# Attention plan from a list scheduler with modelled bank times; maxima banks 2 to 3, score banks 3 to 2

## What was changed

The ring of score banks (RING) goes from 3 to 2, and the banks of the maxima from 2 to 3; PSUM's eight banks stay fully used. The plan is no longer made by one sorted list of fillers with fixed places. The fillers stand in three queues: projections and the chosen keys' output; the inversion and the mix; the maxima. A class `Clocks` keeps an estimated time of TensorE, ScalarE and VectorE and of the banks of psM and psG while the plan is being made. After every main step an item at the head of a queue is taken once its place has come and its bank is free by these clocks, or if it is more than PATIENCE (0.05 of a head) late, or if the head ends. The clocks have no wait for the banks of the scores. The places themselves change too: the maxima of a head end at 0.7 instead of 0.8 of the head before it (0.78 instead of 0.85 in the last head), and the turned maxima come at 0.86 instead of 0.88.

```diff
@@ -1135,8 +1135,9 @@
 MAXIMA = ([(k, i, c) for i in range(GT) for k in (LATENT_KEYS, WINDOW_KEYS) for c in range((i * P) // BANK + 1)]
           + [(CHOSEN_KEYS, 0, 0)])
 NM = len(MAXIMA)
-RING = 3
-MAX_SPAN, ROW_AT = ((0.0, 0.8), (0.0, 0.8), (0.0, 0.8), (0.14, 0.85)), 0.88
+RING, MAX_BANKS = 2, 3
+PATIENCE = 0.05
+MAX_SPAN, ROW_AT = ((0.0, 0.7), (0.0, 0.7), (0.0, 0.7), (0.14, 0.78)), 0.86
 JOBS_SPAN = (0.16, 2.72)
 CHOSEN_OUT_AT, CHOSEN_LAST_AT = 0.09, 0.84
 SR = 3 * HG * GT
@@ -1189,30 +1190,106 @@
     return items + [join for _, join in joins]
 
 
+class Clocks:
+
+
+    def __init__(self):
+        self.pe = self.act = self.dve = self.bank = 0.0
+        self.reduced, self.values = [], False
+
+    def room(self, item):
+
+        if item[0] == "MAX":
+            return len(self.reduced) < MAX_BANKS or self.reduced[-MAX_BANKS] <= self.pe
+        if item[0] in ("G", "MAXROW"):
+            return self.bank <= self.pe
+        return True
+
+    def product(self, us, values=False):
+
+        self.pe += us + (0.15 if values != self.values else 0.0)
+        self.values = values
+
+    def on_act(self, us):
+
+        self.act = max(self.act, self.pe + 0.16) + us
+
+    def on_dve(self, us, at=None):
+
+        self.dve = max(self.dve, self.pe + 0.16 if at is None else at + 0.1) + us
+
+    def step(self, item, columns=0):
+
+        kind = item[0]
+        if kind == "S":
+            self.product(columns / 2400, item[2] == CHOSEN_KEYS)
+            self.on_act(0.16 + 0.00085 * columns / 3)
+        elif kind == "PV":
+            self.product(columns / 2400, True)
+        elif kind == "OUT":
+            self.on_dve(1.2)
+        elif kind == "MAX":
+            key, i, c = MAXIMA[item[2]]
+            w = BANK if key == CHOSEN_KEYS else min((i + 1) * P - c * BANK, BANK)
+            if len(self.reduced) >= MAX_BANKS:
+                self.pe = max(self.pe, self.reduced[-MAX_BANKS])
+            self.product(w / 2400)
+            self.on_dve(0.27 + 0.00095 * w)
+            self.reduced.append(self.dve + 0.1)
+        elif kind == "MERGE":
+            self.on_dve(0.2)
+        elif kind == "INVERT":
+            self.on_dve(1.3)
+        elif kind == "MAXROW":
+            self.product(0.3)
+            self.on_act(0.3)
+            self.bank = self.act + 0.1
+        elif kind == "G":
+            self.pe = max(self.pe, self.bank)
+            wide = item[1:3] in (("v", WINDOW_KEYS), ("plain", "w"), ("turn", "w"))
+            self.product(0.9 if item[1] == "chosen_o" else 1.28 if wide else 0.64)
+            if item[1] != "turn":
+                self.on_act(0.6)
+                self.bank = self.act + 0.1
+            if by_dve(item):
+                self.on_dve(1.4 if item[1] == "turn" else 0.7, self.pe + 0.06 if item[1] == "turn" else self.act)
+                self.bank = self.dve + 0.1
+        elif kind == "JOIN":
+            self.on_act(1.05)
+
+
 def group_plan():
 
-    fill = spread(with_ropes(PROJECT, 1), *JOBS_SPAN)
-    fill += [(0.45, ("INVERT",)), (0.9, ("MIX",))]
+    queues = [spread(with_ropes(PROJECT, 1), *JOBS_SPAN), [(0.45, ("INVERT",)), (0.9, ("MIX",))], []]
     for j in range(HG):
         nxt = (j + 1) % HG
         start, end = MAX_SPAN[j]
-        fill += spread([("MAX", nxt, n) for n in range(NM)], j + start, j + end)
-        fill += [(j + end, ("MERGE", nxt)), (j + ROW_AT, ("MAXROW", nxt))]
+        queues[2] += spread([("MAX", nxt, n) for n in range(NM)], j + start, j + end)
+        queues[2] += [(j + end, ("MERGE", nxt)), (j + ROW_AT, ("MAXROW", nxt))]
         if j:
-            fill += [(j + CHOSEN_OUT_AT, ("G", "chosen_o", j - 1))]
-    fill += [(HG - 1 + CHOSEN_LAST_AT, ("G", "chosen_o", HG - 1))]
-    fill.sort(key=lambda f: f[0])
-    plan = []
+            queues[0].append((j + CHOSEN_OUT_AT, ("G", "chosen_o", j - 1)))
+    queues[0].append((HG - 1 + CHOSEN_LAST_AT, ("G", "chosen_o", HG - 1)))
+    queues[0].sort(key=lambda f: f[0])
+    plan, clocks = [], Clocks()
     for j in range(HG):
         main = main_steps(j)
         total = sum(w for _, w in main)
         at = 0
         for step, w in main:
             plan.append(step)
+            clocks.step(step, w)
             at += w
-            while fill and fill[0][0] <= j + at / total and fill[0][0] < j + 1:
-                plan.append(fill.pop(0)[1])
-    assert not fill
+            here, last = min(j + at / total, j + 1 - 1e-6), step[0] == "OUT"
+            more = True
+            while more:
+                more = False
+                for queue in queues:
+                    if queue and queue[0][0] <= here and (clocks.room(queue[0][1]) or last or queue[0][0] + PATIENCE < here):
+                        item = queue.pop(0)[1]
+                        plan.append(item)
+                        clocks.step(item)
+                        more = True
+    assert not any(queues)
     return plan
 
 
@@ -1292,7 +1369,7 @@
         sums = sb("sums", [SR, P])
         zero, half = sb("zero", [P, 1]), sb("half", [P, HB])
         psS, psO = pb("psS", [P, RING, BANK]), pb("psO", [P, T])
-        psM, psG = pb("psM", [P, 2, BANK]), pb("psG", [P, BANK])
+        psM, psG = pb("psM", [P, MAX_BANKS, BANK]), pb("psG", [P, BANK])
 
         const_in, ones_set, w_in, gates_in = sem("const_in"), sem("ones_set"), sem("w_in"), sem("gates_in")
         g_mm, g_act, g_dve = sem("g_mm"), sem("g_act"), sem("g_dve")
@@ -1614,10 +1691,10 @@
                 if k != CHOSEN_KEYS and (i * P) // BANK == c:
                     dve.sem_inc(m_seen, 1)
                 if k == CHOSEN_KEYS:
-                    ins = dve.tensor_reduce(maxima[:, 2 * GT:3 * GT], psM[:, before % 2, :].rearrange("p (i k) -> p i k", k=KEEP), AX, ALU.max)
+                    ins = dve.tensor_reduce(maxima[:, 2 * GT:3 * GT], psM[:, before % MAX_BANKS, :].rearrange("p (i k) -> p i k", k=KEEP), AX, ALU.max)
                 else:
                     w = min((i + 1) * P - c * BANK, BANK)
-                    scored = psM[:, before % 2, 0:w]
+                    scored = psM[:, before % MAX_BANKS, 0:w]
                     if (i * P) // BANK == c:
                         ins = dve.tensor_tensor_reduce(scored, scored, hide[:, BANK - w:BANK], 1.0, -3.0e38,
                                                        ALU.add, ALU.max, parts[:, k, c, i:i + 1])
@@ -1849,10 +1926,10 @@
             def maxima_piece(j, n, turns, before):
 
                 k, i, c = MAXIMA[n]
-                buf = before % 2
-                if before > 1:
-
-                    pe.wait_ge(m_red, turns + (before - 1))
+                buf = before % MAX_BANKS
+                if before >= MAX_BANKS:
+
+                    pe.wait_ge(m_red, turns + (before - MAX_BANKS + 1))
                 if k == CHOSEN_KEYS:
                     for t in range(GT):
                         last = pe.matmul(psM[:, buf, t * KEEP:(t + 1) * KEEP], Q[0:D, j, 0, t * P:(t + 1) * P], KC[0:D, j, 0, :],
```

## The computation

```python
idx = sort(top_k(x @ w_imp, 64))                 # 64 chosen tokens of a batch
q  = [nq @ w_dq_nope, rope(nq @ w_dq_rope)]      # nq: rms-normed latent of x
k1 = [ckv @ w_dk_nope, rope(x @ w_krope / 16)];  v1 = ckv @ w_dv
ks, vs = rope'd and plain projections of x[idx]
kw, vw = rope'd and plain projections of x
a1 = attn(q, k1, v1, causal)                     # latent keys
a2 = attn(q, ks, vs)                             # chosen keys
a3 = attn(q, kw, vw, causal)                     # window keys
out = (g[0] * a1 + g[1] * a2 + g[2] * a3) @ w_proj
# attn: softmax(q @ k.T / sqrt(96)) @ v
```

## Baseline

| | before |
|---|---|
| time, median of 3 runs | 3463.01 us (3460.42 to 3473.11) |
| the profiled execution's own time | 3468.19 us |
| its span | 3466.4 us |
| mean granted TensorE clock | 0.922 |
| TensorE busy | 2906.3 us (84%) |
| VectorE busy | 1771.5 us (51%) |
| ScalarE busy | 1308.4 us (38%) |
| GpSimd busy | 947.8 us (27%) |

### One profiled run, no edit

The page is one execution under the profiler, slowest core; times in us unless marked ns, Lnnn a source line. Parts: engine busy times, 40 slices in busy tenths (PEclk is TensorE's granted clock), DMA queues, the critical chain, the costliest instruction groups (busy, mean ns, idle before and its releaser), DMA issues. The chain is left out here.

```text
span 3466.4 us, 59142 instructions
## 1 busy us (share of the span) xinstructions
PE 2906.3 (84%) x18981; PEld 1573.0 (45%) x18981; DVE 1771.5 (51%) x4468; ACT 1308.4 (38%) x2731; POOL 947.8 (27%) x711
## 2 busy tenths in 40 slices
PE   4599543479999999999999999999999999654798
PEld 4377433134444444444444444444444444244576
DVE  5555353245555555555554555545555555325553
ACT  2255220134444434444444444444444444202343
POOL 3622110212314223042130421413214123104522
PEclk9999765579999999999999999999999999875899
DMA  5563322133142331423314224143131431444541
GB/s 194 165 172 79 112 97 59 48 108 97 54 111 62 91 95 45 114 62 88 100 40 119 74 72 104 36 119 90 57 105 40 114 96 55 114 164 159 174 114 18
DMA packets 178629, 330.92 MB, mean 95 GB/s; under 512 B 49997, under 2 KB 121225, under 8 KB 171687
## 3 DMA queue, kind: packets, MB, share of 16 engines
q1 hardware_dynamic: 154620, 296.42, 29.0%
q0 software_dynamic: 16768, 25.18, 3.3%
q10 hardware_dynamic: 6955, 5.64, 0.5%
HBM read 174.43 MB, written 65.25 MB: 69 GB/s over the span
## 5 line engine op out<-in xcount | busy, mean ns | idle before, releaser
L1793 ACT ACTIVATE a_prob<-a_psS 128x512 f32<-128x512 f32 (+3 forms) x1536 | 733.6, 490 | 886.0 <-PE a_psS L1878 716.4
L1622 DVE CUSTOM_DVE_ANT_0 a_psM<-a_psM,a_hide 128x128 f32<-128x128 f32 (+3 forms) x1040 | 512.5, 500 | 454.2 <-PE a_psM L1863 445.0
L1898 PE MATMUL a_psO<-a_prob,a_V 128*64 128x512 f32 (+3 forms) x3072 | 597.2, 500 | 0.0
L1625 DVE TENSOR_REDUCE a_parts<-a_psM 128x1 f32<-128x512 f32 x520 | 357.9, 688 | 122.1 <-PE a_psM L1863 116.5
L1863 PE MATMUL a_psM<-a_K,a_Q 96*128 96x512 f16 (+3 forms) x780 | 250.9, 332 | 58.3 <-DMA a_K<-s_kr 16.8
L1358 POOL TENSOR_TENSOR a_o_val<-a_o_val,a_o_inv 128x1024 f32<-128x1024 f32 x48 | 111.5, 2351 | 648.5 <-DMA a_o_inv<-s_inverses 648.5
L1874 PE MATMUL a_psS<-a_Q,a_K 99*128 99x512 f16 (+3 forms) x768 | 254.2, 331 | 21.7 <-DMA a_Q<-a_max_rows 10.8
L1863 PE MATMUL a_psM<-a_KW,a_Q 96*128 96x512 f16 (+3 forms) x780 | 245.6, 332 | 30.3 <-DVE a_parts L1622 21.8
L1898 PEld LDWEIGHTS a_psO<-a_prob,a_V 128*64 128x64 f32 x3072 | 176.8, 135 | 203.3 <-issue 149.9
L1874 PE MATMUL a_psS<-a_Q,a_KW 99*128 99x512 f16 (+3 forms) x768 | 253.0, 329 | 0.0
L1875 PE MATMUL a_psS<-a_Q,a_K 96*128 96x512 f16 (+3 forms) x768 | 252.8, 329 | 0.0
(11 more groups left out here) (305 smaller groups left out, 4811.0 us busy)
## 6 DMA issues: line engine op xcount, KB each, us to landing
a_Q<-a_Qs SPq DMA_DIRECT2D x204, 128.0 KB, 2.7
a_KW<-a_Ws SPq DMA_DIRECT2D x204, 128.0 KB, 2.7
a_o_inv<-s_inverses SPq DMA_DIRECT2D x51, 512.0 KB
a_W<-s_wsplit SPq DMA_DIRECT2D x18, 1024.0 KB, 5.1
a_XB<-s_xt SPq DMA_DIRECT2D x18, 1024.0 KB, 7.0
a_K<-s_kr SPq DMA_DIRECT2D x68, 256.0 KB, 3.1
1w<-in_L_ffn_W SPq DMA_DIRECT2D x16, 1024.0 KB, 7.7
a_o_val<-a_o_raw SPq DMA_DIRECT2D x128, 128.0 KB
```

What stands on the lines that cost most here:

```text
L1622: ins = dve.tensor_tensor_reduce(scored, scored, hide[:, BANK - w:BANK], 1.0, -3.0e38, ALU.add, ALU.max, parts[:, k, c, i:i + 1])
L1625: ins = dve.tensor_reduce(parts[:, k, c, i:i + 1], scored, AX, ALU.max)
L1793: act.activation(prob_of(p)[:, k, at - p % PROBS * P:end - p % PROBS * P], tile, ACT.Exp, scale=EXP_SCALE).then_inc(exp_done, 1)
L1898: last = pe.matmul(psO[64 * k:64 * k + 64, a:(c + 1) * BANK], V[:, k, j, p, :], prob_of(p)[:, k, a - p % PROBS * P:(c + 1) * BANK - p % PR ...
```

## A guess before measuring

TensorE was taken to bound the attention loop, with only its idle time to win. From 3463 us, 56 came off for the maxima waits and 25 were added for the lost scores bank: 3432 us, range 3380 to 3485.

## Measured

Change in run time: -1.1%.

The changed kernel took 3426.64 us (median of four runs, 3424.37 to 3427.84) against 3464.94 us for the kernel before in the same measurement: a ratio of 0.9886, 95% interval 0.9866 to 0.9906, or 38.3 us less. The profiled execution has a span of 3422.6 us at a mean granted TensorE clock of 0.926 (before 3466.4 us, 0.922).

The account below looks back on a forecast made before the run.

Parts of the forecast that it names:

- TensorE sets the pace and only its idle time, 105 us, can be won.: Attention loop: TensorE, busy 1975.02 of 2080 us, sets the pace; the change can only win its idle time, about 105 us.
- The third maxima bank: Maxima products in the attention loop: a third bank gives each piece 0.69 us more, removing 56 us of waits for VectorE.
- The lost scores bank: Scores in attention: two banks instead of three add 25 us of waits, 19 at head starts and 6 later.
- one wait of 0.3 us at each head's start: Third scores unit of each head: waits some 0.3 us for an exponential, once in each of 64 heads, 19 us.
- 6 for all else: Later in the head: 6 us added for the short scores units and for ScalarE's copies and joins.
- maxima pieces and projections give the exponentials time later in the head: Later in the head: maxima pieces and projections stand between scores units and give the exponential time; only 6 us added.
- The way named to the other side: ScalarE joins and copies ahead of exponentials stall TensorE: 100 us more, 3526 us at worst; slower by over 0.5% given 0.22.
- its half: Half of the 100 us of stalls from ScalarE's joins and copies comes: about 3490 us.
- A held-back piece lets other products go ahead: Plan of the attention loop: a maxima piece is held while its bank is full, other products go first; within the 56 us.
- the general bank: Waits for the general bank were to stay about as they are, a few us either way.

## Review

### Why the time came out as predicted, and its terms did not

The forecast was 3432 us in a range of 3380 to 3485; measured were 3426.64 us, 38.3 us less than before where 31 were forecast. That the number fits so well is luck: the gain of the third maxima bank and the list together was forecast some 60 us too small (56 for 116.5), the loss of the scores bank some 53 us (25 for 77.8), and the two errors nearly cancel.

The main cause: TensorE sets the pace in attention, and the third PSUM bank for the maxima takes away its waits for VectorE. By itself, on the old list, it is worth 96.6 us (3543.16 to 3446.58). Taking one of three banks from the scores gives 77.8 us back (3465.35 to 3543.16). The two together leave 18.8 us of gain, and the new list adds 19.9 (3446.58 to 3426.64). These shares hold in this order only: under the new list the swap of banks is worth 133.8 us (3560.43 to 3426.64).

- **"TensorE sets the pace and only its idle time, 105 us, can be won."** The first half fits: in the attention part TensorE was busy 94% of the time before, VectorE 54% and ScalarE 43%. The limit was the step that failed underneath the rest, as it took a wait for idle time. For the same 13,953 matmuls the attention part had TensorE busy 2174.8 us before, 2218.8 with two scores banks, 2196.4 with both bank changes and 2180.1 after. Busy time holds waits: a 512-column matmul is shown 0.38 us long and the next can start after 0.22, so up to 0.16 us of every wait passes for work. The Trainium skill says of the view (page "Perfetto Trace Analysis", section "Per-instruction lifecycle: what the profiler-reported window actually captures") that the end of a TensorE instruction is estimated by the profiler, not observed. The Trainium skill's figure of 215.7 ns from start to start for 512 columns (page "TensorE: Matmul & The Clock Gate", section "Wait — 56ns, not 53.3ns?") agrees with the 0.22 us of this trace.
- **The third maxima bank, forecast at 56 us** (85% of 66 us of idle time, stretched from a part of the loop; over the whole span the waits were 73.8 us). The mechanism held: those waits fell from 73.8 us to 0.7 with the banks swapped and the list unchanged. The term was mis-sized: 96.6 us, of which 22.5 had been counted as busy.
- **The lost scores bank, forecast at 25 us: 19 for one wait of 0.3 us at each head's start and 6 for all else.** This is the worst-sized term; it measured 77.8 us. The wait at the third unit of a head has the forecast length in some heads (0.27 us), but it stands in 44 of the 64 heads and costs 9.1 us in all. The step that failed is the one behind it, that maxima pieces and projections give the exponentials time later in the head. Compared with the kernel before, matmul by matmul, the kernel with only the lost bank waits at 292 scores units, 82.8 us. 49 us of it stand where a 512-column unit comes right behind a short one, and 78 of the 292 right behind a maxima piece. The way named to the other side, ScalarE's joins and copies getting ahead of exponentials for 100 us on top of the 19, was too dear, and its half (50 and 19, 69 us) came nearest to the price; but the waits lie at the pattern of long and short units, so it came near the size for another reason. (With the other terms of the forecast that half gives 3476 us, not the 3490 that it was said to give.)
- **"A held-back piece lets other products go ahead"** was priced within the 85%, and the general bank, which the projections, the turned maxima and the chosen keys' output share, was said to stay about as it is. With nothing held back the changed kernel took 3477.02 us, slower than before. Holding back the items of the general bank brought it to 3442.78 us, holding the maxima as well to 3426.64. So two thirds of what the clocks do comes from the general bank's items. With nothing held back the turned maxima wait there 41.3 us (23.8 + 17.5) behind a projection and the chosen keys' output, and the latter 9.7 us; after the change 3.5 us are left. The earlier places themselves brought nothing (3429.69 us with those of before).
- **The list depends on the banks.** On the banks of before, the new list took 3560.43 us, 95 us more than the old list, with 172.8 us of waits at the maxima banks instead of 73.8. This list cannot be priced apart from the banks that it was planned for.

Open: what the scheduler would make of the old banks if it planned for two maxima banks, and the price of the lost scores bank under the new list. Neither was tried.

### What to carry to other kernels

When the pace-setting engine is pipelined, price a bank by the start-to-start distances and the number of waits (the weight loads' idle time shows more of them), not by the engine's idle time: here 31 us of idle time stood for 78 us of loss. Before moving a buffer from one ring to another, compute for the giving ring how long a unit takes to be produced, to be picked up and to be drained, and compare it with the distance to the reuse. Look first at a long unit behind a short one, where the distance is least: a miss of 0.28 us repeated at 292 places. An order of work made for one set of buffers is to be measured with that set: the same list was the best of these kernels on one set and the worst on the other. And when places shift, look for collisions at every resource that has one buffer only.

### What the runs showed that was not expected

TensorE's busy time for identical work rose by 44.0 us (2174.78 to 2218.81) at the same granted clock of 0.99, only because a scores bank was missing. And a maxima piece of 384 columns ahead of a 512-column unit did not cover its wait with two scores banks: the unit started 0.30 us after it, where the piece takes 0.16.
